# Differential attention of 8 heads: new places for the value steps, the gather and the matmuls for maxima in TensorE's queue

## The chip, the cores and the metric

One core of a Trainium2 chip runs the whole program. The metric is device time in microseconds (us), the median of several runs. TensorE (PE in the profile) does the matrix products, VectorE (DVE) and ScalarE (ACT) read its results from the eight banks of its result memory (psum), GpSimd (POOL) does small work beside them, and SyncE (SP) issues transfers.

## What is computed

The program is a chain of twelve stages (feed-forward layers, experts, four kinds of attention) over an input of 4 batches, 512 tokens, 128 channels. The change touches one of them, the eleventh: differential attention with 8 heads. Cut to that stage:

```python
def _L3_attn_ref(x, Wq, Wk, Wv, norm_w, Wo, bo, diff_weight):
    b, s, e = x.shape                                  # 4, 512, 128
    qs = (x @ Wq.T).reshape(b, s, H, 2, F)             # H = 8, F = 8
    ks_ = (x @ Wk.T).reshape(b, s, H, 2, F)
    vs = (x @ Wv.T).reshape(b, s, H, DH)               # DH = 16
    scores = jnp.einsum('bqhif,bkhif->ibhqk', qs, ks_) * scale
    atts = jax.nn.softmax(scores, axis=-1)
    att = atts[0] - diff_weight * atts[1]
    o = jnp.einsum('bhqk,bkhe->bqhe', att, vs)
    rms = jax.lax.rsqrt(jnp.mean(o * o, axis=(-2, -1), keepdims=True) + eps)
    normed = (o * rms * norm_w).reshape(b, s, e)
    return (normed @ Wo.T + bo) * (1.0 - diff_weight)
```

So there are 4 batches x 16 maps (8 heads, two maps each) of 512 x 512 scores, and each map needs the maximum of every row, an exponential, and a product with the values.

## The kernel before

The function `diff_attention(kind)` serves two stages; with `kind == 3` it is this one, and the tables that the change edits have an entry for each kind. The work is cut into 16 **items** (4 per batch), each with four maps. An item's work on TensorE, all of it in one queue that is written out by the loops of the block `tensor`:

- 16 matmuls for maxima (`peak`, L2107), each 128 queries x 512 keys of one map, into banks 0, 1, 2 in turn. VectorE reduces each to its row maxima (`reduce`, L2386). A bank is written again only when the reduction of the matmul three before it is done. These matmuls run 24 ahead of the scores, so that during item n those of items n+1 (its last eight) and n+2 (its first eight) are issued. I call them P0 to P15 by their order inside the item in which they are issued, and their reductions R0 to R15.
- 2 placings (`place`, L2116 and L2118) that put the queries and the negated maxima together in a bank; ScalarE copies it to `QM` (`shift`, L2282). GpSimd makes the negated maxima (L2550, L2552).
- 16 score matmuls (`score`, L2128), S0 to S15, each followed on ScalarE by an exponential (`exp`, L2275) into `BIG`.
- 4 value steps (`value`, L2138), V0 to V3, of eight recorded matmuls each; they belong to the item before and add up in bank 4. ScalarE takes the sum (`take`, L2289).
- 1 gather (`gather`, L2149) of the item two before: four transposes, whose bank VectorE empties (`keep`, L2021) between R7 and R8.
- In items 0, 4 and 8 two projections for the next batch (`project`, L2086), after S3 and S7, whose banks VectorE frees with `rest` (L2376), after R5 and after R9; ScalarE does `high` and `mid` for each.

Both P and S contract over 64 rows. A map's rows lie in the lower half of the array for even numbers and in the upper half for odd ones (`where`, with `MAPS` counting 0, 1, 2, 3), so S or P with an even number uses one half, with an odd number the other; every other matmul uses all rows.

Scores, placings, gather and projections share four banks (5, 6, 7, 3) in the order in which they stand in `ring`: a unit may be written once the unit **four before it** has been read (`bank_free`). The order in an item is set by the tables: `AHEAD_OF` gives for each of P0 to P15 the score ahead of which it stands; `AT_PLACE`, `AT_VALUE`, `AT_GATHER` and `AT_PROJECT` the scores behind which the rest stands. The other engines' queues do not depend on `AHEAD_OF` and `AT_VALUE`.

Of the kernel before, what the change touches and what calls it, by code (L numbers as in the profile page):

```python
# [128 lines left out]
class Kernel:  # L129
# [1716 lines left out]
    def diff_attention(self, kind):  # L1846
# [96 lines left out]
        PK = 16 // PW  # L1943
        PEAKS = 2 if PAIRED else 3
        LEAD = 24 // PW
        AHEAD_OF = {2: (0, 0, 1, 2, 3, 4, 5, 5, 7, 8, 9, 11, 11, 12, 13, 14), 3: (0, 1, 2, 3, 3, 4, 6, 6, 7, 8, 10, 10, 12, 12, 14, 14)}[kind]
        AT_PLACE = {2: (9,), 3: (10, 12)}[kind]
        AT_VALUE = {2: (4, 7, 11, 14), 3: (4, 8, 10, 14)}[kind]
        AT_VALUE_LAST = (1, 3, 5, 6)
        AT_VALUE_OWN = (9, 11, 14)  # L1950
        AT_TAKE = 0
        AT_TAKE_LAST = 7
        AT_GATHER = {2: 3, 3: 6}[kind]
        AT_KEEP = 4
        AT_PROJECT = (3, 7)
        ACT_KEEPS = kind == 2
        AT_KEEP_ACT = AT_GATHER + 1

        def ended(n):

            return n // GROUP if n >= 0 and n % GROUP == GROUP - 1 else None

        ring = [("place", 0, s) for s in range(stacks)]
        for n in range(items):
            for i in range(16):
                ring.append(("score", n, i))
                if i in AT_PLACE and n + 1 < items:
                    ring.append(("place", n + 1, AT_PLACE.index(i)))
                if i == AT_GATHER and ended(n - 2) is not None:
                    ring.append(("gather", ended(n - 2), 0))  # L1970
# [7 lines left out]
        def bank_of(u):  # L1978
            return banks[RING[turn[u] % len(RING)]]
# [44 lines left out]
        with nc.Block() as block:  # L2024
# [44 lines left out]
            def _(pe):  # L2069
# [15 lines left out]
                def project(b, s, out):  # L2085
                    pe.matmul(out, WQK[:, s, :], nT[:, b * L:(b + 1) * L], start=True, stop=True  # L2086
                              ).then_inc(S["qk_proj"].sem, 1)

                def peak(n, i):
                    qt, jp = divmod(i, 4 // PW)  # L2090
                    if n == 0 and i == 0:
                        pe.wait_ge(quarter.sem, quarter.at(16 * 2 * slots))
                    if n == per_b // 4 and i == 0:
                        pe.wait_ge(stacked[0].sem, stacked[0].at(16 * 2 * slots))
                    if n and n % (per_b // 2) == 0 and i == 0:
                        b, h = divmod(2 * n // per_b, 2)
                        half = stacked[b % 2 * 2 + h]
                        pe.wait_ge(half.sem, half.at(16 * 2 * slots * (b // 2 + 1)))
                    if kind == 2 and i == 0 and n == 0:
                        pe.wait_ge(zeroed.sem, zeroed.at(slots))  # L2100
                    if kind == 2 and i == 0 and n == per_b:
                        pe.wait_ge(filled.sem, filled.at(2 + slots))
                    if PK * n + i >= PEAKS:
                        pe.wait_ge(S["reduced"].sem, at_peak("reduced", n, i - PEAKS))
                    for k in range(PW):
                        r, buf, g, m = where(n, MAPS[PW * jp + k])
                        last = pe.matmul(peaks_at(PK * n + i)[:, k, :], QS[r, buf, g, qt * P:(qt + 1) * P], KM[r, buf, g, m, :],  # L2107
                                         start=True, stop=True)
                    last.then_inc(S["peak"].sem, 1)

                def place(n, s):
                    pe.wait_ge(S["negated"].sem, S["negated"].at(n + 1))
                    bank_free(("place", n, s))
                    out = bank_of(("place", n, s))
                    _, buf, g, _ = where(n, s * slots)
                    pe.matmul(out, self.identb[:], QS[:, buf, g, :], start=True, stop=False)  # L2116
                    for qt in range(TB):
                        last = pe.matmul(out[:, qt * P:(qt + 1) * P], NM[:, qt, s * P:(s + 1) * P],  # L2118
                                         self.identb[:], start=False, stop=qt == TB - 1)
                    last.then_inc(S["placed"].sem, 1)  # L2120
# [23 lines left out]
                def gather(u):  # L2144
                    pe.wait_ge(S["taken"].sem, S["taken"].at(u + 1))
                    bank_free(("gather", u, 0))
                    out = bank_of(("gather", u, 0))
                    for qt in range(TB):
                        last = pe.transpose(out[:, qt * P:(qt + 1) * P], OT[:, qt * P:(qt + 1) * P], self.ident[:])  # L2149
                    last.then_inc(S["gathered"].sem, 1)  # L2150
# [54 lines left out]
                for n in range(items):  # L2205
                    for i in range(16):
                        for p in range(PK * n + LEAD, min(PK * (n + 1) + LEAD, PK * items)):
                            if AHEAD_OF[p - PK * n - LEAD] == i:
                                peak(*divmod(p, PK))
                        score(n, i)  # L2210
                        if i in AT_PLACE and n + 1 < items:
                            place(n + 1, AT_PLACE.index(i))
                        if i == AT_GATHER and ended(n - 2) is not None:
                            gather(ended(n - 2))
                        if i in AT_PROJECT and split_at(n) is not None:
                            u = ("project", split_at(n), AT_PROJECT.index(i))
                            bank_free(u)
                            project(u[1], u[2], bank_of(u))
                        values_at = AT_VALUE if n + 1 < items else AT_VALUE_LAST
                        if i in values_at and n:  # L2220
# [930 lines left out]
```

## Time and profile before

| | us |
|---|---|
| median of 3 runs | 1671.44 (1671.09 to 1673.89) |
| the profiled execution | 1666.19 |
| its span, first to last instruction | 1664.4 |
| of it: items 2 to 13 of this stage | 1419.9 to 1557.3 |

The profile is of one execution. Its page gives the busy time of each engine; the views by stretch, by waits and in order of time are used for a single item, which takes some 11 us. In the timeline "x2" merges neighbours of one kind on an engine, so the second of such a pair starts inside the row's time; a matmul's row is longer than the distance to the next matmul, since they are pipelined.

### The profile page before, as it was taken

The page shows a single profiled execution, that of the slowest core. Times are in us where ns is not written, and L with a number is a line of the kernel's source. Part 1 is how long each engine was busy: PE and PEld are TensorE (multiplying, and loading weights), DVE is VectorE, ACT ScalarE, POOL GpSimd, SP SyncE. Part 2 cuts the span into 40 slices and gives each one's busy share as a digit, 9 for nine tenths or more (in the row PEclk, how much of TensorE's full clock was granted, in tenths as well). Part 3 has the DMA queues.
Part 4 walks back from the last instruction along what each step waited for, and adds up shares of the span by engine and source line. Part 5 has one row for each costly group of instructions (what it writes and reads, how often), then busy time and mean ns, then how long its engine had stood idle before and what let it go on. Part 6 is the DMA issues. An engine that isn't in the chain of part 4 may idle for free. (4 is left out here: it accounts for less than half of the span.)

```text
span 1664.4 us, 29580 instructions
## 1 busy us (share of the span) xinstructions
PE 1417.9 (85%) x9239; PEld 818.5 (49%) x9239; DVE 1197.7 (72%) x2827; ACT 1114.9 (67%) x2522; POOL 460.5 (28%) x610
## 2 busy tenths in 40 slices
PE   4797686999999886794799999998598987999979
PEld 4344573777777675793222222223496451222245
DVE  6477636778788755535999999995743667999565
ACT  3455565888888665453489898886564444888843
POOL 1131433433433253572130202020464001221100
PEclk8699697999999888797799999999699897999989
DMA  2002213212300143212330304002112114222000
GB/s 85 5 1 102 78 49 109 77 36 42 77 1 1 53 123 100 72 54 86 79 90 1 89 1 110 1 1 102 51 49 85 51 39 120 72 70 66 1 1 26
DMA packets 75077, 93.81 MB, mean 56 GB/s; under 512 B 11200, under 2 KB 61504, under 8 KB 74544
## 3 DMA queue, kind: packets, MB, share of 16 engines
q1 hardware_dynamic: 67088, 77.27, 16.4%
q0 software_dynamic: 6144, 12.60, 2.5%
q10 hardware_dynamic: 1696, 2.10, 0.6%
q8 instruction: 77, 1.26, 0.3%
q14 instruction: 72, 0.59, 0.1%
HBM read 57.22 MB, written 34.70 MB: 55 GB/s over the span
## 5 line engine op out<-in xcount | busy, mean ns | idle before, releaser
L2386 DVE TENSOR_REDUCE MAXI<-psum 128x1 f32<-128x512 f32 x768 | 472.8, 682 | 36.1 <-PE psum L2107 32.0
L2275 ACT ACTIVATE BIG<-psum 128x512 f32<-128x512 f32 x768 | 410.6, 608 | 61.2 <-PE psum L2128 54.6
L2107 PE MATMUL psum<-KM,QS 64*128 64x512 bf16 x768 | 255.5, 402 | 41.4 <-DVE MAXI L2386 25.6
L2128 PE MATMUL psum<-QM,KM 64*128 64x512 bf16 x768 | 234.1, 387 | 2.3 <-DVE REST L2376 1.9
L2138 PE MATMUL psum<-BIG,VST 128*32 128x512 f32 x1536 | 204.6, 604 | 4.9 <-ACT OT L2289 4.2
L2973 DVE TENSOR_TENSOR LOWS<-EX,HIGHS 128x1024 fp32r<-128x1024 f32 x128 | 158.2, 1240 | 60.2 <-POOL HIGHS L3029 31.9
L2107 PEld LDWEIGHTS psum<-KM,QS 64*128 64x128 bf16 x768 | 56.8, 94 | 222.8 <-DVE MAXI L2386 194.5
L2915 ACT ACTIVATE EX<-psum 128x512 f32<-128x512 f32 x256 | 154.0, 609 | 17.3 <-PE psum L2830 17.3
L3029 POOL CAST HIGHS<-EX 128x512 fp32r<-128x512 f32 x128 | 109.1, 852 | 177.9 <-ACT EX L2915 114.2
L1214 PE MATMUL psum<-m_XT,m_W 128*128 128x128 f32 x992 | 138.5, 285 | 3.0 <-DVE m_XT L1479 2.6
L2550 POOL CAST NM<-MAXI 128x16 bf16<-128x16 f32 x48 | 12.2, 254 | 428.6 <-DVE MAXI L2386 428.6
L1228 PE MATMUL psum<-BIG,m_H 128*128 x992 | 130.3, 276 | 0.3
L1214 PEld LDWEIGHTS psum<-m_XT,m_W 128*128 128x128 f32 x992 | 127.0, 200 | 7.0 <-DVE m_XT L1479 3.2
L1228 PEld LDWEIGHTS psum<-BIG,m_H 128*128 128x128 f32 x992 | 120.4, 192 | 0.8 <-issue 0.7
L1176 POOL DMA_INDIRECT m_XG<-rows,m_ROWS x96 | 93.3, 971 | 80.9 <-DVE m_ROWS L1416 52.8
L1184 POOL DMA_INDIRECT y<-m_Y,m_ROWS x96 | 94.0, 979 | 73.5 <-DVE m_Y L1492 58.6
L1492 DVE SCALAR_TENSOR_TENSOR m_Y<-psum,m_MASK,m_Y 128x128 f32 x124 | 43.5, 351 | 92.6 <-PE psum L1228 91.8
L2841 PE MATMUL psum<-HIGHS,NH 128*128 128x512 f32 x256 | 109.7, 428 | 0.4 <-DVE LOWS L2973 0.4
L1309 ACT ACTIVATE m_W<-BIG 128x512 f32 x124 | 78.7, 635 | 43.0 <-DVE m_PLACE L1430 38.8
L2128 PEld LDWEIGHTS psum<-QM,KM 64*128 64x128 bf16 x768 | 56.9, 93 | 96.0 <-ACT BIG L2275 82.8
L2843 PE MATMUL psum<-HIGHS,NL 128*128 128x512 f32 x256 | 101.3, 396 | 0.0
L2842 PE MATMUL psum<-LOWS,NH 128*128 128x512 f32 x256 | 100.9, 394 | 0.0
(363 smaller groups left out, 2493.1 us busy)
## 6 DMA issues: line engine op xcount, KB each, us to landing
BIG<-in_w_dram SPq DMA_DIRECT2D x24, 512.0 KB
parts<-PART SPq DMA_DIRECT2D x24, 384.0 KB, 2.6
parts<-PART SPq DMA_DIRECT2D x24, 256.0 KB, 2.3
rows<-N SPq DMA_DIRECT2D x16, 256.0 KB, 2.7
N<-y SPq DMA_DIRECT2D x16, 256.0 KB, 4.1
QS<-parts SPq DMA_DIRECT2D x32, 128.0 KB, 3.8
QS<-parts SPq DMA_DIRECT2D x14, 256.0 KB, 5.8
parts<-PART SPq DMA_DIRECT2D x24, 128.0 KB, 1.8
```

Of the source, the lines that this page charges most:

```text
L1214: last = pe.matmul(up_banks[r % len(up_banks)][:, it * P:(it + 1) * P], W[:, r % DEEP, it * P:(it + 1) * P], XT[:, r % XS, :], start=True, ...
L1228: last = pe.matmul(down_at(r), H[:, r % HS, it * P:(it + 1) * P], DOWN[:, bass.ds(e, 1), it * P:(it + 1) * P].rearrange("p e n -> p (e n)" ...
L2107: last = pe.matmul(peaks_at(PK * n + i)[:, k, :], QS[r, buf, g, qt * P:(qt + 1) * P], KM[r, buf, g, m, :], start=True, stop=True)
L2128: pe.matmul(bank_of(("score", n, i)), KM[r, buf, g, m, kt * P:(kt + 1) * P], QM[r, n % 2, MAPS[at] // slots, :], start=True, stop=True).th ...
L2138: last = pe.matmul(banks[4][32 * j:32 * j + 32, :], VST[:, n % 2, c, j // 2, :], EX[n % 2][:, c, j, :], start=c == 0 and n % GROUP == 0, s ...
L2275: act.activation(EX[n % 2][:, kt, MAPS[j], :], bank_of(("score", n, i)), ACT.Exp, scale=SM_SCALE).then_inc(S["exp"].sem, 1)
L2386: dve.tensor_reduce(MAXI[:, n % 2, qt, columns], peaks_at(PK * n + i), AX, ALU.max, negate=True).then_inc(S["reduced"].sem, 1)
L2841: pe.matmul(banks[4 + j], NH[:, t, :], HIGHS[:, pair(n, kt), j, :], start=kt == 0, stop=False)
L2843: last = pe.matmul(banks[4 + j], NL[:, t, :], HIGHS[:, pair(n, kt), j, :], start=False, stop=kt == TB - 1)
L2915: act.activation(EX[:, kt, j, :], bank_of(("score", n, i)), ACT.Exp, scale=SM_SCALE, accum_out=SUMS[:, n % 2, j, kt:kt + 1]).then_inc(S["e ...
L2973: dve.tensor_tensor(LOWS[:, pair(n, kt)], EX[:, kt], HIGHS[:, pair(n, kt)], ALU.subtract).then_inc(S["low"].sem, 1)
L3029: pool.tensor_copy(HIGHS[:, pair(n, kt), 0, :], EX[:, kt, 0, :]).then_inc(S["high"].sem, 1)
```

## The change

Three entries for `kind == 3` get other numbers.

```diff
-        AHEAD_OF = {2: (0, 0, 1, 2, 3, 4, 5, 5, 7, 8, 9, 11, 11, 12, 13, 14), 3: (0, 1, 2, 3, 3, 4, 6, 6, 7, 8, 10, 10, 12, 12, 14, 14)}[kind]
+        AHEAD_OF = {2: (0, 0, 1, 2, 3, 4, 5, 5, 7, 8, 9, 11, 11, 12, 13, 14), 3: (0, 1, 2, 3, 4, 5, 6, 6, 8, 8, 10, 10, 11, 13, 13, 15)}[kind]
         AT_PLACE = {2: (9,), 3: (10, 12)}[kind]
-        AT_VALUE = {2: (4, 7, 11, 14), 3: (4, 8, 10, 14)}[kind]
+        AT_VALUE = {2: (4, 7, 11, 14), 3: (4, 7, 9, 14)}[kind]
-        AT_GATHER = {2: 3, 3: 6}[kind]
+        AT_GATHER = {2: 3, 3: 5}[kind]
```

Only TensorE's queue changes. In the program before it is, for one item (a bar ahead of each run of matmuls that use the whole array):

```
before: P0 S0 P1 S1 P2 S2 P3 P4 S3 P5 S4 | V0 S5 P6 P7 S6 | G P8 S7 P9 S8 | V1 S9 P10 P11 S10 | pl V2 S11 P12 P13 S12 | pl S13 P14 P15 S14 | V3 S15
after:  P0 S0 P1 S1 P2 S2 P3 S3 P4 S4 | V0 P5 S5 | G P6 P7 S6 S7 | V1 P8 P9 S8 S9 | V2 P10 P11 S10 | pl P12 S11 S12 | pl P13 P14 S13 S14 | V3 P15 S15
```

TensorE, item 7, from V0 (L2138) to V1, before:

```order
L2138 MATMUL psum<-BIG,VST 32x512 x4
L2128 MATMUL psum<-QM,KM 128x512
L2107 MATMUL psum<-KM,QS 128x512 x2
L2128 MATMUL psum<-QM,KM 128x512
L2149 MATMUL psum<-ident,OT 128x128 x4
L2107 MATMUL psum<-KM,QS 128x512
L2128 MATMUL psum<-QM,KM 128x512
L2107 MATMUL psum<-KM,QS 128x512
L2128 MATMUL psum<-QM,KM 128x512
L2138 MATMUL psum<-BIG,VST 32x512 x4
```

and after:

```order
L2138 MATMUL psum<-BIG,VST 32x512 x4
L2107 MATMUL psum<-KM,QS 128x512
L2128 MATMUL psum<-QM,KM 128x512
L2149 MATMUL psum<-ident,OT 128x128 x4
L2107 MATMUL psum<-KM,QS 128x512 x2
L2128 MATMUL psum<-QM,KM 128x512 x2
L2138 MATMUL psum<-BIG,VST 32x512 x4
```

P5 has moved from ahead of V0 to behind it, the gather stands ahead of S6, P6 and P7, and V1 comes one score and two maxima earlier.

TensorE, the same item, from V1 to the second placing (L2116, L2118), before:

```order
L2138 MATMUL psum<-BIG,VST 32x512 x4
L2128 MATMUL psum<-QM,KM 128x512
L2107 MATMUL psum<-KM,QS 128x512 x2
L2128 MATMUL psum<-QM,KM 128x512
L2116 MATMUL psum<-QS,identb 128x512
L2118 MATMUL psum<-identb,NM 128x128 x4
L2138 MATMUL psum<-BIG,VST 32x512 x4
L2128 MATMUL psum<-QM,KM 128x512
L2107 MATMUL psum<-KM,QS 128x512 x2
L2128 MATMUL psum<-QM,KM 128x512
L2116 MATMUL psum<-QS,identb 128x512
L2118 MATMUL psum<-identb,NM 128x128 x4
```

and after:

```order
L2138 MATMUL psum<-BIG,VST 32x512 x4
L2107 MATMUL psum<-KM,QS 128x512 x2
L2128 MATMUL psum<-QM,KM 128x512 x2
L2138 MATMUL psum<-BIG,VST 32x512 x4
L2107 MATMUL psum<-KM,QS 128x512 x2
L2128 MATMUL psum<-QM,KM 128x512
L2116 MATMUL psum<-QS,identb 128x512
L2118 MATMUL psum<-identb,NM 128x128 x4
L2107 MATMUL psum<-KM,QS 128x512
L2128 MATMUL psum<-QM,KM 128x512 x2
L2116 MATMUL psum<-QS,identb 128x512
L2118 MATMUL psum<-identb,NM 128x128 x4
```

V2 has moved from behind the first placing to behind S9, and the maxima stand ahead of the scores instead of between them.

## Rows read from the trace of the kernel before

**Rows 1.** The page: busy time, share and instructions of each engine.
```profile
PE 1417.9 (85%) x9239; PEld 818.5 (49%) x9239; DVE 1197.7 (72%) x2827; ACT 1114.9 (67%) x2522; POOL 460.5 (28%) x610
```

**Rows 2.** Stretches, each from one take to the next: items 2, 6, 7, 8, 14.
```profile
core 0: us, PE busy (x) PEld busy (x) DVE busy (x) ACT busy (x) POOL busy (x), PEclk, DMA share, GB/s
1420.40:1431.48 11.08, 10.49 (x79) 3.14 (x78) 10.20 (x18) 9.84 (x21) 1.95 (x4) 1.00 0.00 0
1466.64:1477.71 11.07, 10.48 (x79) 3.13 (x78) 10.18 (x18) 9.83 (x20) 3.00 (x5) 1.00 0.01 3
1477.71:1489.12 11.41, 10.74 (x79) 3.23 (x78) 10.69 (x19) 9.86 (x21) 0.72 (x3) 1.00 0.00 0
1489.12:1502.13 13.01, 12.63 (x83) 3.66 (x82) 11.66 (x20) 11.83 (x24) 2.99 (x5) 1.00 0.40 126
1557.83:1568.25 10.42, 9.20 (x66) 2.65 (x65) 5.07 (x9) 9.68 (x21) 3.30 (x6) 1.00 0.01 2
```

**Rows 3.** Timeline of PE, from item 6's gather to item 7's V0.
```profile
start us, us, engine line op out<-in xcount [idle before <-releaser]
1469.50 0.66 PE L2149 MATMUL psum<-ident,OT 128*128 128x128 f32 x4
1470.09 0.39 PE L2107 MATMUL psum<-KM,QS 64*128 64x512 bf16 x1
...
1470.62 1.06 PE L2138 MATMUL psum<-BIG,VST 128*32 128x512 f32 x8
...
1472.16 0.39 PE L2116 MATMUL psum<-QS,identb 128*128 128x512 bf16 x1
...
1472.70 1.06 PE L2138 MATMUL psum<-BIG,VST 128*32 128x512 f32 x8
...
1473.70 0.60 PE L2107 MATMUL psum<-KM,QS 64*128 64x512 bf16 x2
...
1475.32 1.07 PE L2138 MATMUL psum<-BIG,VST 128*32 128x512 f32 x8
1476.32 0.39 PE L2128 MATMUL psum<-QM,KM 64*128 64x512 bf16 x1
1476.32 0.60 PE L2107 MATMUL psum<-KM,QS 64*128 64x512 bf16 x2
1476.55 0.59 PE L2128 MATMUL psum<-QM,KM 64*128 64x512 bf16 x2
...
1477.53 0.39 PE L2107 MATMUL psum<-KM,QS 64*128 64x512 bf16 x1 [0.17 <-DVE MAXI L2386]
...
1478.12 0.39 PE L2128 MATMUL psum<-QM,KM 64*128 64x512 bf16 x1
1478.72 0.39 PE L2107 MATMUL psum<-KM,QS 64*128 64x512 bf16 x1 [0.21 <-DVE MAXI L2386]
...
1479.04 1.06 PE L2138 MATMUL psum<-BIG,VST 128*32 128x512 f32 x8
```

**Rows 4.** Timeline of DVE: keep, R8 to R11, R12 onward; last row asked for alone: R0.
```profile
1470.63 0.43 DVE L2021 COPY OS<-psum 128x272 f32<-128x272 f32 x1
1470.98 2.47 DVE L2386 TENSOR_REDUCE MAXI<-psum 128x1 f32<-128x512 f32 x4
1474.16 5.10 DVE L2386 TENSOR_REDUCE MAXI<-psum 128x1 f32<-128x512 f32 x8 [0.71 <-PE psum L2107]
...
1476.78 2.48 DVE L2386 TENSOR_REDUCE MAXI<-psum 128x1 f32<-128x512 f32 x4
```

**Rows 5.** Waits of the whole stage, 1392 to 1580 us: total, times, longest.
```profile
DVE MAXI L2386 <- PE psum L2107: 11.0, 17, 1.5
...
PE psum L2107 <- DVE MAXI L2386: 8.3, 41, 0.4
```

**Rows 6.** Timelines of item 8: first projection and P5 on PE, rest on DVE.
```profile
1489.85 1.12 PE L2086 MATMUL psum<-nT,WQK 128*128 128x512 f32 x2
1490.90 0.39 PE L2107 MATMUL psum<-KM,QS 64*128 64x512 bf16 x1
...
1491.94 0.68 DVE L2376 TENSOR_TENSOR REST<-psum,PART 128x512 f32<-128x512 f32 x1
```

**Rows 7.** Timeline of PE in the other attention stage (kind 2): two maxima behind a value step.
```profile
1040.08 0.39 PE L2107 MATMUL psum<-KM,QS 64*128 64x512 bf16 x2
1040.30 0.38 PE L2128 MATMUL psum<-QM,KM 64*128 64x512 bf16 x2
```

## What the change will do to the time

> **What bounds the kernel now.** The page comes first: TensorE is busy 85% of the span, VectorE 72%, ScalarE 67% [rows 1]. That is an average over twelve stages; the change is worth what it does in this one. The view by stretch, cut at the takes, shows the stage as a beat: a plain item lasts 11.07 us, one in whose front part VectorE has an extra reduction (items 7 and 11; 7 is shown) 11.41, one with projections (4 and 8; 8 is shown) 13.01, item 14 10.42, at a granted clock of 1.00 throughout [rows 2]. No engine fills the beat: PE is busy 10.48 of 11.07 by its overlapping records, DVE 10.18, ACT 9.83. The view of waits says that two engines wait for each other: VectorE 11.0 us for matmuls for maxima, TensorE 8.3 us for reductions [rows 5]. So the beat is a loop through both, and the timeline of one item shows it.
>
> From the timeline I take these prices. A value step holds TensorE 1.00 (1475.32 to 1476.32), the gather 0.59, a placing 0.54 (1472.16 to 1472.70); P or S before such a step, 0.31 to 0.32 from its start (1478.72 to 1479.04) [rows 3]. Two 64-row matmuls of different halves start together (S15 and P0, both 1476.32), two of the same half 0.22 to 0.23 apart (P0 1476.32, S0 1476.55) [rows 3]. I call 0.22 a slot; a slot holds one of each half if the order offers them. On VectorE: reduction 0.46 behind its matmul when VectorE is idle (1473.70 to 1474.16), the next one 0.61 later, then 0.60 each (2.48 for four, the last 0.68 long), keep busy 0.43 and 0.35 to the next reduction [rows 3, 4]. Back on TensorE: a P starts 0.75 behind the start of the reduction three before it (R0 1476.78, P3 1477.53), later 0.74 [rows 3, 4].
>
> With these the old beat closes. From P0 (1476.32): R0 +0.46, R1 +0.61, R2 +0.60, P5 +0.74 = 2.40, which is 1478.72 as recorded; from P5 to the next P0, TensorE never waits: 0.32 to V0, 1.00, two slots and 0.09 of passage (0.53), gather 0.59, 0.53, V1 1.00, 0.53, placing 0.54, V2 1.00, 0.53, placing 0.54, 0.53, V3 1.00 = 8.64, against 8.67 that are left of the recorded 11.07. TensorE's wait sits at P3, P4, P5; VectorE's largest, 0.71 as printed, at P12, behind V2 and a placing [rows 3, 4].
>
> **The change, part by part.** No work is added; GpSimd, VectorE, ScalarE and the transfers keep their queues. Three things change on TensorE.
>
> *Pairs of halves.* Before, each pair "S odd, P even" and "P odd, S even" shares a slot: 32 matmuls in 16 slots. After, P odd and S odd stand together in one run. By runs between the whole-array steps: P15 S15 P0 S0 P1 S1 P2 S2 P3 S3 P4 S4 takes 7 slots (6 before), P5 S5 2, P6 P7 S6 S7 2, P8 P9 S8 S9 2, P10 P11 S10 2, P12 S11 S12 2, P13 P14 S13 S14 2: 19 slots for 16, and one run more. That "P P S S" pairs at all, two maxima together and two scores 0.22 later, is shown by the other stage [rows 7].
>
> *P5 behind V0, and P15 behind V3.* The loop with VectorE now starts one maximum earlier. I walk one plain item from P15's start as zero. S15 and P0 0.22, S0 and P1 0.44. R15 0.46, so P2 at 1.21 and S2 1.43. R0 1.07, P3 1.81, S3 2.03. R1 1.67, P4 2.41, S4 2.63. V0 2.94, P5 3.94, S5 4.16, gather 4.47, P6 and P7 5.06, V1 5.59, P8 and P9 6.59, S8 6.81. If nothing held S9: V2 7.12, P10 8.12, placing 8.65, P12 9.19, placing 9.72, P13 10.26, V3 10.79, next P15 11.79. So the lost pairs and the new start give 11.79, that is +0.72, since the front run is ruled by VectorE as before and the other lost slots and the extra passage stand in TensorE's own part.
>
> *The gather's bank.* A unit of the ring waits for the reader of the unit four before. The gather moves one place forward: S9 now stands four behind it, S10 before. Its bank is emptied by keep, which stands behind R7 on VectorE. Before, keep began 1470.63 and S10 was due only after V1, far behind it [rows 3, 4]. After: P6 is at 5.06, so VectorE, idle, starts R6 at 5.52, R7 6.13, keep 6.73; keep's 0.43 and the 0.06 that also lie between a reduction's end and its P (0.68 of 0.74) let S9 go at 7.22 instead of 6.81. Everything behind is in the same queue: V2, P10 and so on, 0.41 later. Beat 12.20, **+1.13**. The next loop takes up at P15 unchanged, as R14 is due before R15. If keep's release were faster than I take it, at best this part is 0; the upper end is a release as slow as a reduction's 0.74, 0.66 instead of 0.41. I take 0.41, as keep's own record is the nearest.
>
> *Projection items.* The same walk with 1.06 per projection (1489.85 to 1490.90) [rows 6]: P4 3.41, V0 3.94, S5 5.16, gather 5.47, P6 6.06. The first rest stands behind R5; R5 needs P5 (4.94) and starts 5.40, rest 6.00. S6 is four behind the projection in the ring (before it was the gather), so it waits for rest: 6.74 instead of 6.28. Second projection 7.06, V1 8.12, P8 9.12, R8 9.58, R9 10.19, second rest 10.79; the placing needs it: 11.53 instead of 11.17. Then 3.14 as above to P15: 14.67. ScalarE's second mid lies behind that rest, puts off its exponentials and so the second placing by some 0.2. I take 14.9, **+1.9**; without these three holds it is 13.9, +0.9.
>
> *The rest.* In items 7 and 11 VectorE's extra reduction (before: +0.34) falls into a time in which it would wait for P5 and P6; beat 12.20 again, +0.8 each. Item 0 has no value steps but one maximum fewer ahead of the first projection, one VectorE slot of 0.60: +0.6. Item 1 has no gather: lost slots alone, +0.5. Item 14 has no maxima behind P7 but keeps the hold at S9: +1.0 (of 10.42). Item 15: S5 and S6 no longer share a slot, +0.1.
>
> **Sum.** Plain items 2, 3, 5, 6, 9, 10, 12, 13: 8 x 1.13 = 9.0. Items 7, 11: 1.6. Items 4, 8: 3.8. Ends: 2.2. Together **+16.6 us**, 1.0%. The profiled execution took 1666.2, so its like would take 1682.8; it lies 5.2 under the median of 1671.4, to which the same sum gives 1688.0. I forecast **1688**, since medians are what is compared.
>
> One price can be doubted. P0 and S0, of one half, start 0.22 to 0.23 apart [rows 3]. The Trainium skill, "TensorE: Matmul & The Clock Gate", section "Back-to-back issue gap", gives some 131 ns per matmul of 512 columns in a sustained stream of weight loads and matmuls. By that figure each of the two lost slots that count outside the front run would cost 0.13, and the sum would be near 14 us instead of 16.6 (an estimate from that page); the row decides for 0.22.
>
> **The rivals.** *Only part of it shows.* Keep and rest release soon enough, or ScalarE and VectorE were ahead by more than my walk has them: plain items +0.72 (8 x 0.72 = 5.8), items 7 and 11 +0.4 each (0.8), projections +0.9 each (1.8), ends 1.7: +10.1, 1681.5. For it: it needs one error of 0.4 only. Against: each step of the walk up to keep is the same price that closes the old beat.
>
> *Faster: VectorE's hunger is the bound.* VectorE waits once in each item behind V2 and a placing, 0.71, 11.0 us in the stage [rows 4, 5]. The new order takes that pair apart: V2 stands before P10, the placing after it, and the longest stretch without a new maximum falls from 1.8 to 1.5 us. If that wait set the beat, and the score matmuls found their slots behind waiting maxima anyway, eleven items would gain 0.7: -8 us, 1663. It decides if TensorE regains the three slots and S9 is not held: my walk has P10 5.6 behind V0, and only an order in which TensorE reaches it in about 4.5 (one value step more than before stands between them) leaves VectorE as the sole bound. Against: before, TensorE waits for VectorE as well (P3 to P5), so the loop is as long as both parts; my walk has P10 later, not earlier.
>
> *No change.* The two cancel, or the order is not what the queue executes. The row order of the built program shows TensorE's queue changed, so only cancelling is left: 1671.
>
> *Slower by more.* The later exponentials of ScalarE or the negated maxima of GpSimd become a further hold: +0.5 per item more, +23, 1694. The negated maxima follow R7: before, R7 stood 0.60 ahead of keep and so 2.1 ahead of the placing (1470.63, 1472.16) [rows 3, 4]; after, R7 6.13 and placing 9.06 are 2.9 apart, so there is room.
>
> **How the numbers follow.** Forecast (+13 to +20) 0.54; part of it (+4 to +13) 0.25; more (over +20) 0.06; no change (within 0.2%, 3.3 us, about what a measurement of this kernel can tell) 0.05; faster 0.10. Faster 0.10, same 0.05, slower 0.85. The range 1677 to 1693 leaves out the faster and unchanged cases and the top: some 0.2.
>
> **What the profile after would show.** Takes of plain items 12.2 apart, not 11.07, and 14.9 in items 4 and 8. P4 released by VectorE 2.4 behind P15; P6 about 1.1 behind P5. S9 alone, 0.4 behind S8 instead of with it, and keep's end just before it. DVE's wait for maxima up from 11.0 to some 25 us of the stage. If S8 and S9 start together, the bank's hold was wrong; if P odd and S odd start together, the halves were. A beat under 11.07 would overturn the walk: then VectorE, not the loop, was the bound.

## The result: 1689.67 us, 18.2 us slower

| | before | changed |
|---|---|---|
| median of 6 runs each, us | 1671.44 (1670.74 to 1673.89) | 1689.67 (1687.99 to 1692.32) |
| profiled execution, span | 1664.4 | 1682.9 |
| ratio, 95% interval | | 1.0106, 1.0093 to 1.0119 |

The forecast was 1688, +16.6. The page of the changed kernel answers to [rows 1]:

```profile
PE 1442.1 (86%) x9239; PEld 821.8 (49%) x9239; DVE 1200.0 (71%) x2827; ACT 1115.5 (66%) x2522; POOL 460.0 (27%) x610
```

The counts are the same, VectorE (1200.0 for 1197.7) and ScalarE (1115.5 for 1114.9) work nearly as long as before, and TensorE's records cover 24 us more. Where the time went is in the stretches between takes. Items 6, 7, 8 and 14 of the changed kernel, against [rows 2]:

```profile
core 0: us, PE busy (x) PEld busy (x) DVE busy (x) ACT busy (x) POOL busy (x), PEclk, DMA share, GB/s
1472.47:1484.61 12.14, 12.00 (x79) 3.18 (x78) 10.44 (x18) 9.89 (x20) 3.01 (x5) 1.00 0.01 3
1484.61:1496.76 12.15, 12.01 (x79) 3.18 (x78) 10.94 (x19) 9.90 (x21) 0.71 (x3) 1.00 0.00 0
1496.76:1511.66 14.90, 14.10 (x83) 3.79 (x82) 11.57 (x20) 11.85 (x24) 2.99 (x5) 1.00 0.34 109
...
1572.37:1584.04 11.67, 10.68 (x67) 2.88 (x66) 5.51 (x10) 9.83 (x21) 3.29 (x6) 1.00 0.00 1
```

A plain item lasts 12.14 (forecast 12.20; before 11.07), item 7 12.15 (12.20; before 11.41), item 8 14.90 (14.9; before 13.01), item 14 11.67 (11.4; before 10.42). Takes are the cut: the one in item 2 stands at 1420.40 before and 1421.13 after, the one in item 15 at 1568.25 and 1584.04. Between them lie items 2 to 14: 147.85 before, 162.91 after, **+15.1** (forecast 9.0 + 1.6 + 3.8 + 1.0 = 15.4).

One item of the changed kernel on TensorE, from V3 on:

```profile
start us, us, engine line op out<-in xcount [idle before <-releaser]
...
1469.86 1.06 PE L2138 MATMUL psum<-BIG,VST 128*32 128x512 f32 x8
1470.86 0.39 PE L2107 MATMUL psum<-KM,QS 64*128 64x512 bf16 x2
1471.09 0.38 PE L2128 MATMUL psum<-QM,KM 64*128 64x512 bf16 x2
...
1473.23 0.39 PE L2107 MATMUL psum<-KM,QS 64*128 64x512 bf16 x1
1473.45 0.38 PE L2128 MATMUL psum<-QM,KM 64*128 64x512 bf16 x1
1473.76 1.06 PE L2138 MATMUL psum<-BIG,VST 128*32 128x512 f32 x8
1474.76 0.39 PE L2107 MATMUL psum<-KM,QS 64*128 64x512 bf16 x1
1474.98 0.38 PE L2128 MATMUL psum<-QM,KM 64*128 64x512 bf16 x1
1475.29 0.66 PE L2149 MATMUL psum<-ident,OT 128*128 128x128 f32 x4
1475.88 0.39 PE L2107 MATMUL psum<-KM,QS 64*128 64x512 bf16 x2
...
1477.41 0.39 PE L2107 MATMUL psum<-KM,QS 64*128 64x512 bf16 x2
1477.64 0.74 PE L2128 MATMUL psum<-QM,KM 64*128 64x512 bf16 x2
...
1479.31 0.39 PE L2107 MATMUL psum<-KM,QS 64*128 64x512 bf16 x2
```

and VectorE beside it:

```profile
1471.28 3.68 DVE L2386 TENSOR_REDUCE MAXI<-psum 128x1 f32<-128x512 f32 x6 [0.21 <-PE psum L2107]
...
1476.30 1.29 DVE L2386 TENSOR_REDUCE MAXI<-psum 128x1 f32<-128x512 f32 x2 [0.43 <-PE psum L2107]
1477.51 0.43 DVE L2021 COPY OS<-psum 128x272 f32<-128x272 f32 x1
```

From P15 (1470.86) to P4 (1473.23) it takes 2.37, forecast 2.41; R15 starts at 1471.28, 0.42 behind its matmul where 0.46 was taken. P4 and S4 stand 0.22 apart ahead of V0, P5 and S5 0.22 apart between V0 and the gather; P6 comes 1.12 behind P5 (forecast 1.12). The row at 1477.64 is the hold: two scores in 0.74, where the two at 1471.09, which start together, take 0.38. S8 starts at 1477.64, S9 0.36 later, just behind the end of keep (1477.51 + 0.43 = 1477.94). The waits of the stage, against [rows 5]:

```profile
PEld psum L2107 <- DVE MAXI L2386: 70.3, 111, 1.7
...
DVE MAXI L2386 <- PE psum L2107: 28.6, 64, 1.9
...
PEld psum L2128 <- DVE OS L2021: 5.2, 11, 0.5
...
PE psum L2107 <- DVE MAXI L2386: 0.4, 1, 0.4
```

VectorE's hunger went from 11.0 to 28.6 us (forecast some 25), and there is a wait that the kernel before does not have: TensorE's weight load for a score waits for keep (OS), 11 times. TensorE's own wait for reductions has not gone, although its row fell from 8.3 to 0.4: most of it now stands at the weight load of the maxima, whose row was this before:

```profile
PEld psum L2107 <- DVE MAXI L2386: 32.6, 57, 1.5
```

In item 8 the predicted holds by rest are both there:

```profile
1501.16 0.39 PE L2107 MATMUL psum<-KM,QS 64*128 64x512 bf16 x2
1501.80 0.39 PE L2128 MATMUL psum<-QM,KM 64*128 64x512 bf16 x2 [0.26 <-DVE REST L2376]
```
```profile
1505.94 0.38 PE L2128 MATMUL psum<-QM,KM 64*128 64x512 bf16 x1
1506.70 0.38 PE L2116 MATMUL psum<-QS,identb 128*128 128x512 bf16 x1 [0.39 <-DVE REST L2376]
```

Without a hold the second row of each pair would stand 0.22 and 0.31 behind the first; the holds are 0.42 and 0.45 (0.46 and 0.36 by the walk).

What the beats do not explain is 3 us of the 18.2. The two profiles here are 18.5 apart: 2.3 less ahead of the stage, 3.0 more from the first shift to the take in item 2, 15.1 in items 2 to 14, 2.7 more behind the last take. What stands outside these items is taken up under `after_again`.

### The profile page after: what moved, and what is told of

Read it like the earlier page. It is cut to its first block and busy times, and to the rows that moved or that the text cites. A ratio compares the mean times of both kernels' runs of the same rounds, so it can differ in the third digit from the quotient of the medians.

```text
span 1682.9 us, 29580 instructions
## 1 busy us (share of the span) xinstructions
PE 1442.1 (86%) x9239; PEld 821.8 (49%) x9239; DVE 1200.0 (71%) x2827; ACT 1115.5 (66%) x2522; POOL 460.0 (27%) x610
## 5 line engine op out<-in xcount | busy, mean ns | idle before, releaser
L2107 PE MATMUL psum<-KM,QS 64*128 64x512 bf16 x768 | 245.1, 404 | 35.4 <-DVE MAXI L2386 17.8
L2138 PE MATMUL psum<-BIG,VST 128*32 128x512 f32 x1536 | 205.4, 607 | 4.9 <-ACT OT L2289 4.2
L2915 ACT ACTIVATE EX<-psum 128x512 f32<-128x512 f32 x256 | 154.0, 609 | 17.3 <-PE psum L2830 16.6
L2550 POOL CAST NM<-MAXI 128x16 bf16<-128x16 f32 x48 | 12.2, 253 | 443.0 <-DVE MAXI L2386 443.0
L1309 ACT ACTIVATE m_W<-BIG 128x512 f32 x124 | 78.7, 635 | 43.1 <-DVE m_PLACE L1430 38.8
L2914 ACT ACTIVATE HIGHS<-psum 128x512 fp32r<-128x512 f32 x128 | 77.8, 608 | 15.9 <-PE psum L2843 15.9
```

The lines of the kernel that those rows point to most:

```text
L2138: last = pe.matmul(banks[4][32 * j:32 * j + 32, :], VST[:, n % 2, c, j // 2, :], EX[n % 2][:, c, j, :], start=c == 0 and n % GROUP == 0, s ...
L2915: act.activation(EX[:, kt, j, :], bank_of(("score", n, i)), ACT.Exp, scale=SM_SCALE, accum_out=SUMS[:, n % 2, j, kt:kt + 1]).then_inc(S["e ...
```

## The experiments

The theory: the stage's beat is a loop through TensorE and VectorE, and the change lengthens it by lost pairs of halves, by P5 and P15 behind value steps, and by S9 held by keep. The rivals: halves cost nothing; S9's lateness costs nothing; the maxima's places or the value steps are alone to blame. Beats are read from the takes in each profile. "Items 2 to 14" is the time from the take in item 2 to that in item 15, "start" from the stage's first shift to the take in item 2.

| kernel | ratio to before, 95% | plain item | item 8 | items 2 to 14 | start |
|---|---|---|---|---|---|
| before | | 11.07 | 13.01 | 147.8 | 27.6 |
| changed | 1.0106 (1.0093 to 1.0119) | 12.14 | 14.90 | 162.9 | 30.5 |
| keep_early | 1.0073 (1.0045 to 1.0101) | 11.78 | 14.90 | 158.7 | 30.5 |
| after_halves | 1.0067 (1.0042 to 1.0091) | 11.72 | 14.47 | 157.9 | 27.7 |
| after_halves_keep | 1.0032 (1.0016 to 1.0049) | 11.36 | 14.48 | 153.7 | 29.6 |
| before_halves | 1.0084 (1.0053 to 1.0116) | 12.04 | 14.35 | 160.0 | 29.1 |
| ahead_only | 1.0069 (1.0046 to 1.0091) | 11.68 | 15.35 | 158.8 | 30.6 |
| value_gather_only | 1.0055 (1.0034 to 1.0076) | 11.75 | 13.43 | 157.1 | 27.4 |
| first_items_old | 1.0097 (1.0070 to 1.0124) | 12.15 | 14.91 | 162.6 | 27.0 |
| retuned | 0.9964 (0.9948 to 0.9980) | 10.82 | 13.03 | 145.6 | 27.3 |

**keep_early**: the changed kernel with keep two reductions earlier.

```diff
-        AT_KEEP = 4
+        AT_KEEP = 3
-                        if i == AT_KEEP + 1 and n > per_b and (n - 1) % per_b == 0:
+                        if i == 5 and n > per_b and (n - 1) % per_b == 0:
```

> The changed kernel, with keep moved on VectorE from behind R7 to behind R5 in this stage. Theory (the loop through TensorE and VectorE, and S9 held by the gather's bank until keep is done): keep is then over before S9 is due, S8 and S9 start together, and the plain item falls from 12.14 to about 11.75 us; items 4 and 8 stay at 14.9, since there rest holds S6 and the placing; item 14 11.1. In all 4.7 us less than the changed kernel, about 13 more than before. Rival (S9 is late for another reason, or its lateness costs nothing because VectorE rules the beat): the plain item stays at 12.14 or grows by a few hundredths, since R6 and R7 now stand behind keep.

The plain item is 11.78, items 4 and 8 stay at 14.90. In the timeline keep stands behind R5, and S8 and S9 go together:

```profile
1442.88 0.69 DVE L2386 TENSOR_REDUCE MAXI<-psum 128x1 f32<-128x512 f32 x1 [0.22 <-PE psum L2107]
1443.68 0.44 DVE L2021 COPY OS<-psum 128x272 f32<-128x272 f32 x1
```
```profile
1445.34 0.38 PE L2128 MATMUL psum<-QM,KM 64*128 64x512 bf16 x2
```

So 0.36 of each item was the gather's bank, and the walk without that hold (11.79) is what is left. Items 2 to 14 fall by 4.2 us, 4.7 was expected.

**after_halves**: the changed kernel with the maxima's maps in another order, so that P and S of one number use different halves.

```diff
+        PEAK_MAPS = {2: MAPS, 3: (1, 0, 3, 2)}[kind]
...
-                        r, buf, g, m = where(n, MAPS[PW * jp + k])
+                        r, buf, g, m = where(n, PEAK_MAPS[PW * jp + k])
...
-                    own_maps = MAPS[PW * jp:PW * jp + PW]
+                    own_maps = PEAK_MAPS[PW * jp:PW * jp + PW]
```

> The changed kernel, with the maps of the maxima taken in the order 1, 0, 3, 2, so that P with an even number uses the upper half of the array and P with an odd number the lower: P and S of the same number, which stand together in the new order, then use different halves. Same work, same places, same waits. Theory (19 slots for 16 are part of the loss): P5 and S5 share a slot again, P4 and S4 too, the gather comes 0.43 earlier, and with keep still behind R7 the plain item falls from 12.14 to about 11.75; items 4 and 8 from 14.9 to 14.6. In all 5.6 less than the changed kernel. Rival (which half a matmul uses costs nothing; the loss comes from the later P5 and P15 and the bank alone): 12.14 as it is.

11.72 and 14.47, items 2 to 14 5.0 us shorter (5.6 expected): halves cost time. P4 and S4, and P5 and S5, now start in the same hundredth, and the gather 0.32 behind P5:

```profile
1436.34 0.39 PE L2108 MATMUL psum<-KM,QS 64*128 64x512 bf16 x1 [0.21 <-DVE MAXI L2387]
1436.34 0.39 PE L2129 MATMUL psum<-QM,KM 64*128 64x512 bf16 x1
...
1437.66 0.39 PE L2108 MATMUL psum<-KM,QS 64*128 64x512 bf16 x1
1437.66 0.39 PE L2129 MATMUL psum<-QM,KM 64*128 64x512 bf16 x1
1437.98 0.66 PE L2150 MATMUL psum<-ident,OT 128*128 128x128 f32 x4
```

**before_halves**: the same three edits on the kernel before.

> The kernel before, with the same swap of the maxima's maps (1, 0, 3, 2) and nothing else. No place, no wait and no amount of work changes; only the pairs S odd with P even and P odd with S even, which shared a slot, now meet in one half. Theory (slots): the plain item grows from 11.07 to about 12.5, items 4 and 8 from 13.0 to 14.9, in all about 21 us more than before, more than the change itself cost. Rival (halves cost nothing): 11.07, no difference in the median.

The direction is the theory's, by far: nothing is moved, no wait is added, and a plain item grows from 11.07 to 12.04, items 4 and 8 from 13.01 to 14.35. The size is not: 12.5, 14.9 and 21 us were expected, and items 2 to 14 grew by 12.2. Four times in an item the pair that should have been lost was not. Behind V3 the queue has S15 P0 S0 P1 S1 P2 S2, where S15 and P0 now use the upper half, S0 and P1 the lower:

```profile
1485.92 0.39 PE L2129 MATMUL psum<-QM,KM 64*128 64x512 bf16 x2
1486.15 0.38 PE L2108 MATMUL psum<-KM,QS 64*128 64x512 bf16 x2
1486.36 0.38 PE L2129 MATMUL psum<-QM,KM 64*128 64x512 bf16 x2
1486.58 0.38 PE L2108 MATMUL psum<-KM,QS 64*128 64x512 bf16 x1
```

The two scores start together although P0 stands between them, then the two maxima. S0 overtook P0. The changed kernel's trace has it too: its queue reads V3 P15 S15 P0 S0, and above the two P start together at 1470.86 and the two S at 1471.09. So each half takes its matmuls in their order, but a matmul whose half is free passes one whose half is taken. It does not pass one that waits for another engine: in [rows 3] S3 starts at 1478.12, with the P4 it stands behind and which waits for a reduction. S3's own half had no matmul since P3 (1477.53), and its bank had been read: ScalarE's exponentials of S15 and S0 were over by 1477.83.

```profile
1476.05 1.78 ACT L2275 ACTIVATE BIG<-psum 128x512 f32<-128x512 f32 x3
```

The slots of a run are therefore the larger count of the two halves, unless a wait lies inside. With that count the same walk gives 12.1 and 14.4 for this kernel; that was worked out after the run, so it is a fit and not a test.

**ahead_only**: the kernel before with the new `AHEAD_OF` alone.

> The kernel before with the new places of the matmuls for maxima alone; value steps and gather stay at their old places. Theory: the loop starts at P15 and ends at P4 as in the changed kernel, the pairs are lost, but S10 waits for keep instead of S9 and has time: plain item about 11.7, items 4 and 8 15.2, in all about 14 us more than before. Rival (the maxima's places alone are good, as they spread VectorE's work, and the loss comes from the value steps and the gather): at or under 11.07.

11.68, item 8 15.35, items 2 to 14 +10.9 (14 was expected for the whole), the median's ratio 1.0069. The rival, that spreading the maxima is good in itself, falls. In item 4 the first rest holds the gather, which stood right behind S6:

```profile
1452.68 0.63 PE L2149 MATMUL psum<-ident,OT 128*128 128x128 f32 x4 [1.04 <-DVE REST L2376]
```

**value_gather_only**: the changed kernel with the old `AHEAD_OF`.

> The changed kernel with the old places of the matmuls for maxima: only value steps and gather are moved. Theory: P5 stays ahead of V0 so the front run is as before, but the gather stands behind S5, P6 and P7 behind it come later, keep behind R7 comes later and S9, now four behind the gather, waits for it: plain item 11.8, items with an extra step of VectorE 12.2, items 4 and 8 13.5, in all about 10 us more than before. Rival (the loss of the change is the maxima's places alone): 11.07 and no difference.

11.75, 12.15 in items 5, 9 and 13, 13.43 in items 4 and 8, items 2 to 14 +9.2 (about 10 was expected for the whole). The rival, that the maxima's places alone are to blame, falls too. Per plain item ahead_only costs 0.61, value_gather_only 0.68, and the two together 1.07: less than the sum of 1.29, as two changes to one loop can.

**after_halves_keep**: both remedies on the changed kernel.

> The changed kernel with both remedies at once: the maps of the maxima swapped so that P and S of one number use different halves, and keep behind R5. Theory: the two losses are different things, so both go: plain item about 11.33, items 4 and 8 14.6, the stage 4.7 us shorter than with the swap alone, still some 5.6 longer than before because P5 and P15 stand behind a value step and rest holds S6. Rival (both remedies act on one and the same wait): 11.7, as with either alone.

11.36 and 14.48, items 2 to 14 9.2 us less than the changed kernel; the two remedies alone gave 4.2 and 5.0. They are two different losses and they add. What remains over before is 5.9 us, 0.29 of it in each plain item. The walk puts the 0.29 to the one run more (V2 and the first placing no longer stand together, and P5 and S5 are a run of their own, 0.32 long), and the 1.47 of items 4 and 8 mostly to the rest's hold; no run takes these two away.

**first_items_old**: the changed kernel with the old `AHEAD_OF` in items 0 and 1.

```diff
+        FIRST_AHEAD = (0, 1, 2, 3, 3, 4, 6, 6, 7, 8, 10, 10, 12, 12, 14, 14)
...
-                            if AHEAD_OF[p - PK * n - LEAD] == i:
+                            if (FIRST_AHEAD if kind == 3 and n < 2 else AHEAD_OF)[p - PK * n - LEAD] == i:
```

> The changed kernel, but in items 0 and 1 the maxima keep their old places; from item 2 on everything is as changed. Item 2 began 3.0 us later, counted from the stage's first shift, in the changed kernel than before, against 1.1 of my walk, and its profile shows a second spell of half clock of 3.41 us in item 1, which the two kernels without the new maxima's pairs lost (before, after_halves) do not have. Theory (the lost slots of the first items set off that spell, and the spell is the missing 1.9): no second spell, the way from the first shift to the take of item 2 is 39.7 as 38.6 before plus 1.1 of item 2 itself, not 42.7, and the whole is 3 us less than the changed kernel. Rival (the spell comes with any program at that place by chance, or the 1.9 is the slots alone): the spell is there, or the way stays above 41.

The ways of that text run to the take in item 3, one item further than "start" in the table: 38.6 before, 42.7 changed, 38.8 here, 0.9 shorter than expected. But the theory had no second spell of half clock, and there is one, as long as in the changed kernel and some five us behind the first shift:

```profile
1400.05:1403.46 3.41, 3.40 (x9) 0.60 (x9) 2.31 (x5) 2.16 (x4) 0.00 (x0) 0.50 0.01 5
```

So the short way does not come from the old order having no second spell. And the median, 1686.67, is 3.0 under the changed kernel's, measured at another time, with overlapping runs (1682.76 to 1691.21). The next pair of runs takes away what is left of the theory.

**after_again and before_again**: both kernels once more, unedited.

> The changed kernel once more, unedited, for its profile. The question is which parts of the 18.5 us between the two profiles belong to the change: the stage before its item 2, where the first profile of the changed kernel has a second spell of half clock, and the two parts outside the stage, which the change does not touch (2.3 less ahead of the stage, 2.8 more behind it). Theory (the spell follows from the order of the first two items): the spell is there again and items 0 and 1 last 30.5 us from the first shift to the take in item 2; items 2 to 14 repeat to a few hundredths; what lies ahead of and behind the stage moves by some us. Rival (the spell is chance): items 0 and 1 last about 28.6.

> The kernel before once more, unedited, for the same question. Theory: no second spell, items 0 and 1 last 27.6 us, plain items 11.07, and what lies ahead of and behind the stage moves by some us. Rival (chance): items 0 and 1 last 30 or so with a second spell.

The changed kernel's first profile had a second spell of half clock in item 1, its second profile had none. Both views are by stretch from the first shift to the take in item 2; the row of 3.40 us is the spell:

```profile
1390.59:1421.13 30.54, 28.10 (x134) 7.02 (x132) 23.57 (x39) 22.59 (x43) 4.93 (x9) 0.80 0.46 121
...
1409.70:1413.10 3.40, 3.40 (x15) 0.63 (x14) 2.10 (x5) 1.56 (x4) 0.00 (x0) 0.50 1.02 233
```
```profile
1397.32:1424.69 27.37, 24.36 (x134) 6.51 (x132) 23.59 (x39) 22.53 (x44) 4.93 (x9) 0.97 0.53 135
```

With a granted clock of 0.80 over the stretch items 0 and 1 last 30.54, with 0.97 27.37, in the same program; before had 27.55 at 0.84 both times. keep_early and ahead_only, which also have the new places of the maxima, have a second spell too and take 30.5 and 30.6 for this way; after_halves and after_halves_keep, with the same places, have none. So my theory of the spell falls: it does not follow from the order of the first items alone. What the change costs items 0 and 1 is hidden under the clock, -0.2 to +3.0 in two profiles. Items 2 to 14 repeat to 0.04 us (147.86 and 162.94), and the second pair of profiles is 16.3 apart as a whole where the first was 18.5. Outside the stage, what the change does not touch: from the span's start to the first shift 1392.9 and 1398.0 before, 1390.6 and 1397.3 after, which is scatter. Behind the last take 78.2 both times before, and 80.9 and 80.3 after, with a lower granted clock there:

```profile
1586.20:1664.40 78.20, 65.34 (x305) 37.41 (x303) 52.73 (x135) 27.92 (x48) 0.60 (x1) 0.93 0.04 14
```
```profile
1602.00:1682.90 80.90, 68.18 (x305) 40.22 (x303) 52.83 (x135) 27.80 (x48) 0.60 (x1) 0.89 0.04 14
```

The same 305 matmul records take 65.3 and 68.2 us of TensorE, VectorE the same 52.7 and 52.8. Over all profiles that way falls in two groups: 78.1 or 78.2 at a granted clock of 0.93 (both of before, keep_early, retuned), and 80.3 to 82.1 at 0.87 to 0.91 (all others). keep_early has the changed order and is in the first group, so the order as such does not decide it. What does was not tried.

**retuned**: the kernel before with places chosen for the loop.

```diff
-        AHEAD_OF = {2: (0, 0, 1, 2, 3, 4, 5, 5, 7, 8, 9, 11, 11, 12, 13, 14), 3: (0, 1, 2, 3, 3, 4, 6, 6, 7, 8, 10, 10, 12, 12, 14, 14)}[kind]
+        AHEAD_OF = {2: (0, 0, 1, 2, 3, 4, 5, 5, 7, 8, 9, 11, 11, 12, 13, 14), 3: (0, 1, 2, 2, 3, 4, 5, 6, 6, 8, 9, 10, 11, 12, 14, 14)}[kind]
...
-        AT_VALUE = {2: (4, 7, 11, 14), 3: (4, 8, 10, 14)}[kind]
+        AT_VALUE = {2: (4, 7, 11, 14), 3: (3, 5, 9, 14)}[kind]
...
-        AT_GATHER = {2: 3, 3: 6}[kind]
-        AT_KEEP = 4
+        AT_GATHER = {2: 3, 3: 8}[kind]
+        AT_KEEP = 5
```

(`post`, another piece of VectorE's work, keeps its place, as in keep_early.)

> The kernel before with places chosen for the loop that the earlier runs showed: maxima ahead of scores 0, 1, 2, 2, 3, 4, 5, 6, 6, 8, 9, 10, 11, 12, 14, 14, value steps behind scores 3, 5, 9 and 14, gather behind 8, keep behind R9. V0 stands behind S3 and V1 behind S5, so that the front run asks for fewer maxima in one go, and the gather has its four units of room. Theory: plain item about 10.7 instead of 11.07, items 4 and 8 13.0 as before, in all 2.4 us less than before. Rival (the kernel before already sits at a floor set by an engine alone): 11.07 or more.

It is faster than both: median 1665.60 of 10 runs against 1672.56 of 23, ratio 0.9964 (0.9948 to 0.9980). Item 6, and the stage's wait that answers to [rows 5]:

```profile
1470.56:1481.37 10.81, 10.21 (x80) 3.09 (x78) 10.28 (x18) 9.64 (x20) 3.01 (x5) 1.00 0.01 3
```
```profile
DVE MAXI L2386 <- PE psum L2107: 9.8, 29, 1.4
```

A beat of 10.82 where 10.7 was expected, 2.2 us in items 2 to 14 where the whole gain was put at 2.4. From the first shift to the last take the stage is 2.9 us shorter (190.5 for 193.4). The median's 7 us (6.0 by the ratio, with an interval from 3.3 to 8.7) is more than that; the rest is not accounted for.

## Why the prediction was right, and where it was not

- **The bound.** A loop through both engines, PE to DVE to PE: right. The times that were read again after the change held: P15 to P4 2.37 for 2.41, P5 to P6 1.12 for 1.12, and S9 starts 0.49 behind the start of keep (1477.51 to 1478.00), as taken.
- **Plain items, +1.13 each:** measured +1.07. The parts separately: keep's hold 0.41, measured 0.36 (keep_early); the rest +0.72, measured 0.71.
- **Lost pairs: "19 slots for 16" failed.** The step took the queue's order as the order of execution. The runs show that halves overtake each other, so the run P15 to S4 has 6 slots by count, and it is 18 for 16. It did not hurt here, because that run is ruled by VectorE; the same assumption cost my expectation for before_halves 0.5 us per item.
- **Which two slots count** is not what either count says. after_halves gives 0.42 back for 2 x 0.22, and its rows show them: P5 with S5, and P4 with S4. The second stands at the end of the front run, where P4 waits for a reduction and S4 in the same half can only follow it; the count there is 6 before and after. So of the plain item's 1.07 the runs show 0.36 for the hold and 0.42 for these two slots; 0.29 is left for the one run more (after_halves_keep).
- **The price of a slot.** The 131 ns per matmul of the Trainium skill, "TensorE: Matmul & The Clock Gate", section "Back-to-back issue gap", would have made two lost slots worth 0.26 (an estimate from that page); after_halves got 0.42 back, and P5 and S5 stand 0.22 apart. The measurement decides for 0.22.
- **Projection items, +1.9:** measured +1.89. Both rest holds are in the trace, 0.42 and 0.45 for 0.46 and 0.36.
- **Items 7 and 11, +0.8:** +0.74. **Item 14, +1.0:** +1.25; the forecast of 11.4 was 0.25 short, and what makes it longer was not looked for.
- **Items 0 and 1, +1.1: missed**, -0.2 and +3.0 in two profiles, by the granted clock at the stage's start. Item 15, +0.1: nothing (7.26 from take to take in both).
- **The total:** 16.6 forecast, 18.2 measured with an interval from 15.5 to 19.9. The stage's items 2 to 14 carry 15.1 for 15.4, and that is what the walk earned. The rest is not the walk's: the items before them cost -0.2 or +3.0 for the 1.1 forecast, and the part behind the last take 2.2 or 2.7 for nothing. That the total came within 1.6 us is in part luck.
- **The rivals.** "Only part of it" needed keep to release in time: it did not. "VectorE's hunger is the bound": the hunger grew from 11.0 to 28.6 us. The longest stretch between two maxima did not shrink as the rival had it, from 1.8 to 1.5 us: it was 1.86 before (1471.85 to 1473.70) and is 1.90 after (P9 1477.41 to P10 1479.31), since the hold at S9 lies inside it. In keep_early, without the hold, it is 1.53 (1448.81 to 1450.34) and the beat still 11.78, so a shorter stretch alone does not make the item shorter. That the kernel before was not at a floor either is shown by retuned.

## What to carry to other kernels

When a queue is written by hand, count slots by half of the array, run by run between the steps that use all of it; look apart at the pair behind the last wait of a run, whose lost slot the count does not show (P4 with S4). Then walk one item through all engines with the prices of its own trace; the walk closes on the old beat before it is trusted with the new one. Moving a step by one place in a ring of banks also moves every wait that counts places: look which unit now stands four behind it, and what its reader is queued behind. Spread the work of the hungriest engine only as far as the engine that feeds it loses nothing by it.

## What the runs showed of the hardware that was not expected

- Two 64-row matmuls of different halves do not keep the queue's order: in before_halves S15 and S0 start together with P0 between them, and in the changed kernel P15 and P0 with S15 between them. A matmul behind one that waits for another engine stayed behind it (S3 with P4 at 1478.12). The Trainium skill, "TensorE: Matmul & The Clock Gate", section "Step-by-step: what each phase is for", has weight loads alone pulled ahead and says that the matmuls "stay in program order"; for matmuls of different halves these rows show otherwise, and the measurement decides.
- The granted clock at the same place of the same program was 0.80 in one execution and 0.97 in another over some 27 to 31 us, and the stretch lasted 30.54 and 27.37. Two single profiles should be compared in the part where the clock is 1.00 in both.
